# One low part in four moved from VectorE to GpSimd in the second sweep over the adjacency matrix

## The diff under test

In every second block of the second sweep, the low part of the second half is made by GpSimd. TensorE waits for it on a semaphore of its own, whose count the third sweep now continues. GpSimd's loop over the slabs is unrolled, as the `diag` of each slab has to find its place between the low parts.

```diff
+        def low_on_pool(k, hf):
+            return k % 2 == 1 and hf == 1
+
+        def lows2(k, hf, on_pool):
+            return sum(low_on_pool(i, h) == on_pool for i in range(k + 1) for h in range(HALVES) if (i, h) <= (k, hf))
...
-            with pool.Fori(0, SLABS) as slab:
-                wait_alone(pool, y_made, slab + 1)
-                wait_alone(pool, d_row_ps, slab + TURN)
+            def diagonal(slab):
+                pool.wait_ge(y_made, slab + 1)
+                pool.wait_ge(d_row_ps, slab + TURN)
                 nc.gpsimd.tensor_tensor(diag[:, :].rearrange("p (c i) -> p c i", c=QT),
...
+            diagonal(0)
+            for k in range(READS2):
+                if low_on_pool(k, HALVES - 1):
+                    slot = split2(k)[2]
+                    here = slice(HALF, 2 * HALF)
+                    pool.wait_ge(hi_made, k * HALVES + HALVES)
+                    nc.gpsimd.tensor_tensor(ring_lo[:, slot, here], ring[:, slot, here],
+                                            a_hi[:, (HALVES * slot + 1) % HIGHS, :].bitcast(f32),
+                                            ALU.subtract).then_inc(pool_lo_made, 1)
+                if k - 1 in start2[:-2]:
+                    diagonal(start2.index(k - 1) + 1)
...
             def low_parts(this):
                 for hf in range(HALVES):
                     here = slice(hf * HALF, (hf + 1) * HALF)
+                    if low_on_pool(this[3], hf):
+                        continue
...
-                    pe.wait_ge(lo_made, turn)
+                    if low_on_pool(this[3], hf):
+                        pe.wait_ge(pool_lo_made, lows2(this[3], hf, True))
+                    else:
+                        pe.wait_ge(lo_made, lows2(this[3], hf, False))
...
-                    pe.wait_ge(pool_lo_made, k * HALVES + hf + 1)
+                    pe.wait_ge(pool_lo_made, lows2(READS2 - 1, HALVES - 1, True) + k * HALVES + hf + 1)
```

More of the change, by code:

```diff
@@ L519, in _ @@
             assert made[0] == CONSTANTS
-            with pool.Fori(0, SLABS) as slab:
-                wait_alone(pool, y_made, slab + 1)
-                wait_alone(pool, d_row_ps, slab + TURN)
+            def diagonal(slab):
+                pool.wait_ge(y_made, slab + 1)
+                pool.wait_ge(d_row_ps, slab + TURN)
                 nc.gpsimd.tensor_tensor(diag[:, :].rearrange("p (c i) -> p c i", c=QT),
                                         ident[:, :].unsqueeze(1).to_broadcast([P, QT, P]),
-                                        deg[:, ds(slab * QT, QT)].unsqueeze(2).to_broadcast([P, QT, P]),
+                                        deg[:, slab * QT:(slab + 1) * QT].unsqueeze(2).to_broadcast([P, QT, P]),
                                         ALU.mult).then_inc(diag_made, 1)
+            diagonal(0)
[9 more added lines that the diff above has]
+                    diagonal(start2.index(k - 1) + 1)
             def add_part(group):
```

## The computation

```python
def _lap_mul(A, x):
    d = 1.0 / jnp.sqrt(jnp.sum(A, axis=-1))
    return d[:, None] * (A @ (d[:, None] * x))

h = jnp.maximum(_layernorm(x), 0.0)
z = leaky_relu(_lap_mul(A, h) @ W1 + b1, negative_slope=0.1)
sq = jnp.sum(z * z, axis=-1)
d2 = jnp.maximum(sq[:, None] + sq[None, :] - 2.0 * (z @ z.T), 0.0)
S = jnp.exp(-jnp.sqrt(d2 + 1e-10) / 2.0)
S = jnp.where(rank_in_row(S) < 4, S, 0.0)
out = x + _lap_mul(S + A, h) @ W2 + b2
```

## Baseline

| | before |
|---|---|
| median of 3 runs | 3016.15 us |
| the profiled execution, its own time | 3021.77 us |
| its span in the trace | 3019.8 us |
| TensorE busy | 2671.4 us (88%) |
| VectorE busy | 2361.8 us (78%) |
| ScalarE busy | 1385.0 us (46%) |
| GpSimd busy | 1094.6 us (36%) |
| HBM traffic over the span | 250 GB/s |

### One profiled run, no edit

How to read it: one execution, slowest core, us unless ns; L and a number is a source line. 1 busy time by engine, 2 the same in 40 slices (tenths; PEclk the granted TensorE clock), 3 DMA queues, 4 the chain that set the end, 5 groups by cost and what they waited for, 6 DMA issues and landing times. The chain is left out here.

```text
span 3019.8 us, 28030 instructions
## 1 busy us (share of the span) xinstructions
PE 2671.4 (88%) x10050; PEld 1703.7 (56%) x10050; DVE 2361.8 (78%) x1189; ACT 1385.0 (46%) x1615; POOL 1094.6 (36%) x677
## 2 busy tenths in 40 slices
PE   2245677899999999898999999999999999999987
PEld 1232223334677777655677777777777777644443
DVE  7988788787899999799978788887888888822233
ACT  2220000000477777545676666766766666512221
POOL 0000000000000000000566666677666666667773
PEclk8677889999999999999999999999999999999999
DMA  9999999898889988400344554555555555699993
GB/s 354 361 366 364 347 380 362 353 359 319 338 340 349 351 326 324 153 1 0 99 170 159 177 163 146 182 161 161 181 157 157 164 159 168 214 347 396 397 383 139
DMA packets 159338, 756.77 MB, mean 251 GB/s; under 512 B 17137, under 2 KB 56306, under 8 KB 75250
## 3 DMA queue, kind: packets, MB, share of 16 engines
q1 hardware_dynamic: 104498, 697.48, 61.3%
q0 software_dynamic: 17408, 33.57, 4.9%
q10 hardware_dynamic: 37312, 24.12, 2.6%
HBM read 721.55 MB, written 33.55 MB: 250 GB/s over the span
## 5 line engine op out<-in xcount | busy, mean ns | idle before, releaser
L544 POOL TENSOR_TENSOR ring_lo<-ring,a_hi 128x1024 fp32r<-128x1024 f32 x320 | 769.8, 2437 | 594.4 <-ACT a_hi L720 594.4
L744 ACT ACTIVATE row<-psum,nsq_col 128x1536 f32<-128x1536 f32 (+1 forms) x384 | 536.7, 1400 | 476.2 <-PE psum L1185 436.4
L1015 DVE MAX8 v_all<-row 128x8 f32<-128x8192 f32 x64 | 556.2, 8691 | 206.8 <-ACT row L744 206.8
L872 DVE TENSOR_TENSOR acc<-acc,ring 128x2048 f32<-128x2048 f32 x224 | 513.9, 2294 | 86.0 <-DMA ring<-at_blocks 79.8
L1020 DVE FIND_INDEX8 i_all<-v_all,row 128x8 uint32<-128x8192 f32 x64 | 555.8, 8684 | 0.0
L1089 PE MATMUL psum<-ring,hw 128*128 128x512 f32 x896 | 443.0, 652 | 121.6 <-DMA ring<-at_blocks 121.4
L525 POOL TENSOR_TENSOR diag<-ident,deg 128x512 f32<-128x512 f32 x16 | 26.1, 1631 | 1204.4 <-PE psum L1157 1123.6
L1178 PE MATMUL psum<-z_hi 128*128 128x512 f32 x1024 | 429.4, 419 | 24.8 <-ACT row L744 22.8
L1179 PE MATMUL psum<-z_lo,z_hi 128*128 128x512 f32 x1024 | 405.9, 396 | 0.0
L1089 PEld LDWEIGHTS psum<-ring,hw 128*128 128x128 f32 x896 | 182.0, 209 | 372.4 <-issue 279.6
L903 DVE TENSOR_TENSOR ring_lo<-ring,a_hi 128x1024 fp32r<-128x1024 f32 x288 | 344.2, 1249 | 22.8 <-ACT a_hi L647 21.1
(11 more groups left out here) (123 smaller groups left out, 2747.0 us busy)
## 6 DMA issues: line engine op xcount, KB each, us to landing
ring<-at_blocks SPq DMA_DIRECT2D x592, 1024.0 KB, 5.2
ring_more<-at_blocks SPq DMA_DIRECT2D x64, 1024.0 KB, 21.9
partials<-part_out POOLq DMA_DIRECT2D x64, 256.0 KB, 4.8
hw_table<-hw_out ACTq DMA_DIRECT2D x4, 1024.0 KB, 9.4
partials<-part_out SPq DMA_DIRECT2D x16, 256.0 KB, 5.5
gat<-x ACTq DMA_DIRECT2D x16, 256.0 KB, 27.9
part_in<-partials ACTq DMA_DIRECT2D x16, 256.0 KB, 33.0
gat<-w_table,i_all POOLq DMA_INDIRECT x256, 5.8
```

The costliest lines, as they stand in the source:

```text
L544: nc.gpsimd.tensor_tensor(ring_lo[:, k % RING, here], block[:, here], high3(k, hf).bitcast(f32), ALU.subtract).then_inc(pool_lo_made, 1)
L744: nc.scalar.activation(rows[t % 2][:, start * SLAB:(start + size) * SLAB], bank(GROUP_BANKS * (n % 2), size), ACT.Identity, scale=2.0, bia ...
L872: nc.vector.tensor_tensor(acc[:, :], acc[:, :], ring[:, pos % RING, :], ALU.add).then_inc(added, 1)
L1015: nc.vector.max(v_all[:, t, :], rows[t % 2][:, :]).then_inc(max_found, 1)
```

## Timing with the edit

New time over old: 1.019, so slower.

The changed kernel takes 3073.97 us (median of 4 runs, 3068.94 to 3083.3), the kernel before 3018.52 us beside it: a ratio of 1.019, 95% interval 1.0156 to 1.0224. It is slower by about 55 us. The profiled execution has a span of 3070.2 us, 50.4 us longer than before.

A forecast was written before the change was run, and what follows sets the result against it. VectorE was taken as the engine with least to spare in the second sweep. Its 35 us more, partly absorbed, plus a little from TensorE waiting for slow low parts, made about 30 us more: 3046 us, range 3022 to 3076.

The forecast's parts named there:

- the size (30 us): Whole kernel: about 30 us more, with nothing later giving it back; slower was given 0.84.
- VectorE and GpSimd get in each other's way: Second sweep: z_lo on VectorE takes 0.68 us, 1.53 beside a diag; diag on GpSimd 1.04 at best, 2.09 at worst.
- A low part of GpSimd charges VectorE 1.7 us: Second sweep: a low part has twice a diag's columns, so costs VectorE 1.7 us against the diag's 0.86.
- The low part of GpSimd itself takes 4.4 us: Second sweep: GpSimd's low part goes from 2.4 to some 4.4 us, like the third sweep's longest, 4.45.
- a loop with TensorE of about 6 us: Second sweep: high part, slow low part and product (1.05 + 4.4 + 0.5 us) per two blocks, adding a little.
- A relief of 1.2 us against a charge of 1.7, 72 times: Second sweep: per two blocks VectorE is relieved of 1.22 us and charged 1.7, 35 us more in all, part absorbed.
- The way to the other side: Second sweep: the charge stays under 1.2 us through interleaving or pauses, giving about 3005 us; faster had chance 0.07.

## Afterwards

### Why the direction was right and the size wrong

**The main cause.** While GpSimd runs a subtraction that reads SBUF, VectorE doesn't get on with an instruction that has both inputs in SBUF, nor with its `tensor_scalar`, which has one: it stands until GpSimd's is over. This stretch of VectorE's instructions is called the hold here. Moving 72 low parts of 1.2 us relieves VectorE of 88 us, and exposes it to 72 holds. With GpSimd writing the same 72 tiles but reading nothing (three fills, 2.9 us, in place of a subtraction of 2.56), the same semaphores and the same relief, the kernel took 3005.4 us, 16 us less than before instead of 55 more. With VectorE making all its low parts and GpSimd subtracting 71 tiles nobody waits for, it took 3128.3 us, 107 more. The hold is the loss; relief without it is a small gain. At most slab ends (14 of 15 in the changed kernel) it is not a low part that is held longest, but one of the steps of z ahead of it, 8 times the `tensor_scalar`, with the same effect: the next low part comes late.

**Slower, about 55 us: the direction came as forecast, the size (30 us) didn't.** The direction rests on the right conflict, the two engines holding each other up, but not on the sum that was made of it: that sum had VectorE 35 us busier, and VectorE was 10 us less busy. To that extent the direction was luck. Point by point:

- *VectorE and GpSimd get in each other's way, as the small subtraction z_lo on VectorE and the small product diag on GpSimd stretch each other.* Right, and it was read from the right rows. The Trainium skill, "SBUF — State Buffer", section "Who interferes with whom", states that a VectorE instruction with two SBUF inputs contends with a GpSimd instruction that reads SBUF, and that whoever is first blocks the other for a whole instruction. The trace agrees: a low part of VectorE beside a 2.90 us one of GpSimd took 3.40 us, and a subtraction with one input in PSUM kept its 0.68 to 0.70 us all 10 times that it ran wholly beside one of GpSimd's.
- *A low part of GpSimd charges VectorE 1.7 us.* This is no constant. Taken as what VectorE's instructions in the sweep last beyond the shortest of their line, it was 0.9 us in the change ((83.6 - 16.6) / 72), 1.6 us with the 16 low parts at the slabs' heads (in each slab's second block) given back to VectorE, 1.9 us with only those 16 on GpSimd. The likely reading is that it is what is left of GpSimd's 2.5 us when VectorE wants to run, so that it depends on how busy VectorE is just then.
- *The low part of GpSimd itself takes 4.4 us, and closes a loop with TensorE of about 6 us.* Wrong: 2.56 us in the median, 3.88 at most, and TensorE waited 0.9 us for it in all (its weight loads 5.1 us). The 4.45 us was the longest of 320 in the third sweep, taken as if it were the rule. In the kernel with 71 spare subtractions, where VectorE has hardly a pause, three of them did last longer: 5.3, 7.1 and 23.9 us.
- *A relief of 1.2 us against a charge of 1.7, 72 times: 35 us more work for VectorE, less what its pauses absorb.* This is the step that failed. In the change VectorE's busy time fell by 10 us (2361.8 to 2351.8), and the kernel lost 55 all the same. The sum added up VectorE's work over the sweep, where it had to be asked which of its instructions TensorE waits for. That is the first low part of a slab's second block, which comes behind the 2.6 us for z, when TensorE has no finished low parts in stock. By the spacing of TensorE's products (0.227 us from start to start at full pace) the wait for it cost 7.5 us beyond pace in 16 slabs before, and 40.6 in the change, 33 us more. The second block is one that GpSimd has a low part in, in all 16 slabs. With only those 16 low parts on GpSimd the kernel took 3052.5 us, 33 more than before, 2.1 us each.
- *Nothing was reckoned for TensorE's clock.* After a wait of 2.4 us the granted clock was 0.60 on average over the next 4 us (largely the 1.2 GHz level), and matmuls started 0.43 us apart in place of 0.23. Over the sweep the clock went from 0.98 to 0.94.
- *The way to the other side: a charge under 1.2 us, then 3005 us.* Its condition came true (0.9 us on average), and the kernel was slower by 55 us nonetheless. An average charge under the relief doesn't help where the single one is 2.2 us at the wrong place.

The heads are not the whole of it. With their 16 low parts back on VectorE the kernel still took 3055.2 us, 36 more than before, since the other 56 then hold VectorE 1.6 us each. The parts don't add (33 and 36 against 55): VectorE waits for high parts 70.3 us in the changed kernel (21.1 before) and so takes later holds in idle time. Its low parts are stretched by 35 us in sum there, and by 95 us with only the other 56 on GpSimd. How the 55 us divide between heads and the rest within the change itself is read from the spacings alone: of 58 us in the sweep, 42 lie in the second blocks of the slabs (33 of them in that one wait), 4 in the third, 10 in the other blocks from the fourth on, 1 in the first.

### What to carry to other kernels

An engine that looks free may still take its time from another: look in the trace for a pair of instructions of the two that overlap, and see how much longer each is than alone, with the kinds of inputs beside it. Then charge the hold where it falls, on the instruction that the bottleneck waits for next, and not against the engine's sum. If work must go to GpSimd beside a busy VectorE, the part to give is one that reads nothing from SBUF, and one whose time doesn't meet VectorE coming late out of a serial stretch.

### What the runs showed of the hardware that wasn't expected

- Fills of GpSimd (0.955 us for 128 x 1024, reading nothing) did not stretch VectorE's low parts (median 1.222 us, longest 2.086, as before), but did stretch its `tensor_scalar` with a single SBUF input (0.486 to 1.272 us). Subtractions stretched it to 2.49 us in the change. So two inputs in SBUF are not the only form that is held.
- GpSimd mostly loses little itself: its subtraction of 1024 columns had a median of 2.56 us in the changed kernel's second sweep, against 2.40 us in the third, while VectorE stood up to 2.2 us. But its loss is not bounded to one instruction of VectorE. Behind a run of VectorE's low parts it took 3.88 us in the change, and with 71 spare subtractions, which leave VectorE no pause, one took 23.9 us: VectorE ran 22 instructions with both inputs in SBUF without a break, and GpSimd got on only when one with an input in PSUM came.
- Work on an idle engine can cost its whole length: 15 spare tiles of 2.5 us, 37 us in all on GpSimd, on data that nobody else touched, made the kernel 36 us longer.
